# Down projection of an adaLN feed-forward by seven products per pair of batches

**Trace summary.** How to read it: one execution, slowest core, us unless ns; L and a number is a source line. 1 busy time by engine, 2 the same in 40 slices (tenths; PEclk the granted TensorE clock), 3 DMA queues, 4 the chain that set the end, 5 groups by cost and what they waited for, 6 DMA issues and landing times.

```text
span 1702.6 us, 20293 instructions
## 1 busy us (share of the span) xinstructions
PE 1666.6 (98%) x7500; PEld 756.3 (44%) x7500; DVE 1223.8 (72%) x1425; ACT 793.1 (47%) x652; POOL 78.0 (5%) x61
## 2 busy tenths in 40 slices
PE   8998989999999999999999999999999999999999
PEld 3344444444444444444444444444444444444444
DVE  3986788898889987888888888887545534544543
ACT  2565566323333333787878778776212112111110
POOL 1034000000011011000000000000000000000000
PEclk8999999999999999999999999999999999999999
DMA  9662503543566666877777777777665655655752
GB/s 332 232 222 93 187 1 124 198 173 127 185 182 200 200 234 238 312 268 253 256 251 258 256 246 246 258 255 268 231 233 199 231 213 197 251 201 188 272 205 90
DMA packets 102188, 364.66 MB, mean 214 GB/s; under 512 B 11442, under 2 KB 14050, under 8 KB 82418
## 3 DMA queue, kind: packets, MB, share of 16 engines
q1 hardware_dynamic: 93634, 347.15, 58.2%
q10 hardware_dynamic: 8496, 16.78, 2.7%
HBM read 217.72 MB, written 146.17 MB: 214 GB/s over the span
## 4 chain that ended last, share of the span: by engine, by line
PE 80%; DVE 8%; DMA 5%; ACT 3%; issue 2%; SPq 1%; POOL 0%; POOLq 0%; DVEq 0%; ACTq 0%
PE psum L1478 10%; PE psum L1480 10%; PE psum L1479 10%; PE psum L1522 8%; PE psum L1523 7%; PE psum L1524 7%; PE psum L1573 7%; PE psum L1575 7%; PE psum L1574 7%; DMA hmem<-up_scr 4%; PE psum L1399 3%; PE psum L1386 2%; DVE hmax L987 1%; PE psum L1407 1%; DVE hmem L1321 1%
## 5 line engine op out<-in xcount | busy, mean ns | idle before, releaser
L1478 PE MATMUL psum<-hmem 128*128 128x512 f16 x768 | 291.1, 379 | 0.0
L1479 PE MATMUL psum<-hmem 128*128 128x512 f16 x768 | 291.1, 379 | 0.0
L1480 PE MATMUL psum<-hmem 128*128 128x512 f16 x768 | 291.1, 379 | 0.0
L1573 PE MATMUL psum<-hmem 128*128 128x512 f16 x752 | 285.1, 379 | 2.3 <-DVE hmem L1326 2.3
L1574 PE MATMUL psum<-hmem 128*128 128x512 f16 x752 | 285.0, 379 | 0.0
L1575 PE MATMUL psum<-hmem 128*128 128x512 f16 x752 | 285.0, 379 | 0.0
L826 ACT ACTIVATE wgs<-hmem,K 128x2048 int16<-128x2048 f32 x48 | 96.2, 2004 | 389.2 <-DMA hmem<-up_scr 383.0
L1522 PE MATMUL psum<-hmem,wgs 128*128 128x512 f16 x672 | 254.7, 379 | 5.4 <-ACT hmem L694 3.3
L1524 PE MATMUL psum<-hmem,wgs 128*128 128x512 f16 x672 | 254.7, 379 | 0.0
L1523 PE MATMUL psum<-hmem,wgs 128*128 128x512 f16 x672 | 254.7, 379 | 0.0
L1321 DVE SCALAR_TENSOR_TENSOR hmem<-wgs,K 128x2048 int16<-128x2048 int16 x47 | 110.4, 2349 | 87.4 <-ACT wgs L826 85.8
(11 more groups left out here) (165 smaller groups left out, 2065.2 us busy)
## 6 DMA issues: line engine op xcount, KB each, us to landing
gate_scr<-hmem SPq DMA_DIRECT2D x48, 1024.0 KB, 5.0
hmem<-gate_scr SPq DMA_DIRECT2D x48, 1024.0 KB, 7.7
hmem<-up_scr SPq DMA_DIRECT2D x48, 1024.0 KB, 7.4
up_scr<-hmem SPq DMA_DIRECT2D x47, 1024.0 KB, 4.9
hmem<-x_in SPq DMA_DIRECT2D x32, 1024.0 KB, 7.7
wgs<-g_scr SPq DMA_DIRECT2D x48, 512.0 KB, 5.1
hmem<-xT_in SPq DMA_DIRECT2D x16, 1024.0 KB, 5.6
out<-hmem ACTq DMA_DIRECT2D x15, 1024.0 KB, 5.5
```

What stands on the lines that cost most here:

```text
L1478: T.matmul(half[m % 2][:, o, :], hi, ah, start=(kt == 0), stop=False)
L1479: T.matmul(half[m % 2][:, o, :], hi, al, start=False, stop=False)
L1480: last = T.matmul(half[m % 2][:, o, :], lo, ah, start=False, stop=(kt == HK - 1))
L1573: T.matmul(half[u][:, t, :], ah, hi, start=first, stop=False)
```

**Timings so far.**

| what | value |
|---|---|
| median of 3 runs | 1703.66 us (1703.4 to 1704.67) |
| profiled execution, its own time | 1704.42 us |
| its span | 1702.6 us |
| TensorE busy | 1666.6 us (98%) |
| VectorE busy | 1223.8 us (72%) |
| ScalarE busy | 793.1 us (47%) |
| GpSimd busy | 78.0 us (5%) |
| mean granted TensorE clock | 0.993 |

**Reference program.**

```python
x = act_qdq(x)                               # here x is the normed input
up = act_qdq(x @ lpbq_dequant(w_up).T)
gate = act_qdq(x @ lpbq_dequant(w_gate).T)
sig = fixed_qdq_u16(jax.nn.sigmoid(gate))
gate = act_qdq(gate * sig)
o = act_qdq(gate * up)
return o @ lpbq_dequant(w_down).T            # the caller adds its own x to this
```

**Change tried.** The down projection takes the seven-product scheme for pairs of batches, with the output transposed (hidden columns in the partitions, tokens along the free axis), so that weights become the stationary operand. Its weight combinations (7 matrices of 128 x 128 for each of 12 units) are formed by GpSimd during the gate stage (four additions or subtractions more per unit). The chunk's high part is now rounded to a fixed grid, by two ScalarE passes (by VectorE for the first three chunks); the low part is 0.25 x value minus the high part. VectorE forms four combinations per pair and chunk index. Three partial results per pair are copied from PSUM by ScalarE (`carry_out`), added to the residual by GpSimd (`pad`), and finished by VectorE (`result`). Products 1, 6 and 5 accumulate in the same two PSUM banks, with a copy between them; 7 and 4 share two others. The loops of the stage are unrolled. Core of the diff:

```diff
-            def o_chunk(n, p, uses):
-                dve.wait_ge(e_uq, n + 1)
-                V.scalar_tensor_tensor(oq, gin2[p], k("cO"), uq[p], ALU.mult, ALU.mult).then_inc(e_oq, 1)
-                dve.wait_ge(e_oq, n + 1)
-                wait(dve, e_mm, n - 1)
-                V.tensor_copy(o_hi[p], oq).then_inc(e_hi, 1)
-                dve.wait_ge(e_hi, n + 1)
-                V.tensor_tensor(o_lo[p], oq, o_hi[p], ALU.subtract).then_inc(e_split, 1)
...
-                                T.matmul(half[u][:, t, :], ah, hi, start=first, stop=False)
-                                T.matmul(half[u][:, t, :], ah, lo, start=False, stop=False)
-                                last = T.matmul(half[u][:, t, :], al, hi, start=False, stop=end)
...
+            def w_lower(t):
+                if t >= NUH:
+                    p, d = t % 2, t - NUH
+                    pool.wait_ge(prep_w, NG + t + 1)
+                    nc.gpsimd.tensor_tensor(mat(p, 1), mat(p, 6), mat(p, 0), ALU.add).then_inc(prep_s, 1)
+                    nc.gpsimd.tensor_tensor(mat(p, 5), mat(p, 4), mat(p, 6), ALU.subtract).then_inc(prep_s, 1)
+                    pool.wait_ge(prep_s, 4 * d + 1)
+                    nc.gpsimd.tensor_tensor(mat(p, 3), mat(p, 1), mat(p, 4), ALU.subtract).then_inc(prep_s, 1)
+                    pool.wait_ge(prep_s, 4 * d + 3)
+                    nc.gpsimd.tensor_tensor(mat(p, 6), mat(p, 2), mat(p, 3), ALU.subtract).then_inc(prep_s, 1)
+                    src, hi, lo = mats[p], unit_hi[p], unit_lo[p]
+                else:
+                    src, (hi, lo) = prep[t % 2][0], [half_slice(w, t) for w in (wu_hi, wu_lo)]
+                pool.wait_ge(prep_hi, NG + t + 1)
+                nc.gpsimd.tensor_tensor(lo, src, hi, ALU.subtract).then_inc(prep_lo, 1)
...
+            def pad(i, kind):
+                q = 4 * i + kinds.index(kind)
+                pool.wait_ge(x_moved[q % XR], 32 * (q // XR) + 16)
+                pool.wait_ge(d_copy, 6 * i + {"c11": 2, "c21": 4, "c22": 6, "c12": 6}[kind])
+                nc.gpsimd.tensor_tensor(xr[q % XR], xr[q % XR], carry[kind == "c21"], ALU.add).then_inc(d_add, 1)
+            for i in range(B // 2):
+                pad(i, "c11")
+                pad(i, "c21")
+                pad(i, "c22")
+                pad(i, "c12")
...
+            def quant_up(n):
+                act.wait_ge(e_in[n % 2], 32 * (n // 2) + 32)
+                wait(act, e_split, n - 2)
+                nc.scalar.activation(uq[n % 3], pin2[n % 2], ACT.Identity, scale=k("cu")).then_inc(e_uq, 1)
...
+            def upper_o(n):
+                i, u, c = n // 6, n // 3 % 2, n % 3
+                if u == 0 and i >= 2:
+                    act.wait_ge(d_t, dt_count(i - 2, 1, c))
+                    act.wait_ge(p_done[3], used(i - 2, c))
+                if u == 1 and i >= 1:
+                    act.wait_ge(d_t, dt_count(i - 1, 4, c))
+                    act.wait_ge(p_done[1], used(i - 1, c))
+                    act.wait_ge(p_done[2], used(i - 1, c))
+                act.wait_ge(e_oq, n + 1)
+                hi = o_both(n)[:, 0, :]
+                nc.scalar.activation(hi, uq[n % 3], ACT.Identity, scale=1.0 / 64.0, bias=k("mg")).then_inc(e_up, 1)
+                act.wait_ge(e_up, n - 2)
+                nc.scalar.activation(hi, hi, ACT.Identity, scale=16.0, bias=k("mh")).then_inc(e_hi, 1)
+            def carry_out(i, n):
+                k_ = (1, 6, 5)[n]
+                if n == 0:
+                    wait(act, d_add, 4 * i)
+                if n == 1:
+                    wait(act, d_add, 4 * i - 2)
+                if n == 2:
+                    act.wait_ge(d_add, 4 * i + 1)
+                for g in R2:
+                    act.wait_ge(p_done[k_], ready(i, g))
+                    nc.scalar.activation(carry[n == 1][:, g, :], x_bank[:, g, :], ACT.Identity, scale=k("cD")).then_inc(d_copy, 1)
+            act.wait_ge(gg_ok, NCH)
+            for n in range(2, 5):
...
+                    store_out(i - 1, "c12")
+                    store_out(i - 1, "c21")
+                    if more:
+                        upper_o(n0)
+                    carry_out(i, 0)
+                    if more:
+                        upper_o(n0 + 1)
+                        quant_up(n0 + 3)
+                        upper_o(n0 + 2)
+                        quant_up(n0 + 4)
+                        quant_up(n0 + 5)
+                    store_out(i, "c11")
+                carry_out(i, 1)
+                if i == 0:
+                    upper_o(n0)
+                    upper_o(n0 + 1)
+                elif more:
+                    upper_o(n0 + 3)
+                    upper_o(n0 + 4)
+                carry_out(i, 2)
+                if i == 0:
...
+            def quant_o(n):
                 dve.wait_ge(e_uq, n + 1)
-                V.scalar_tensor_tensor(oq, gin2[p], k("cO"), uq[p], ALU.mult, ALU.mult).then_inc(e_oq, 1)
-                dve.wait_ge(e_oq, n + 1)
-                wait(dve, e_mm, n - 1)
-                V.tensor_copy(o_hi[p], oq).then_inc(e_hi, 1)
+                V.scalar_tensor_tensor(uq[n % 3], gin2[n % 2], k("cO"), uq[n % 3], ALU.mult, ALU.mult).then_inc(e_oq, 1)
+            def lower_o(n):
                 dve.wait_ge(e_hi, n + 1)
-                V.tensor_tensor(o_lo[p], oq, o_hi[p], ALU.subtract).then_inc(e_split, 1)
-                dve.wait_ge(e_split, n + 1)
-
...
+            def whole_o(n, parts):
+                dve.wait_ge(e_uq, n + 1)
+                for v in parts:
+                    q, hi, lo = uq[n % 3][:, v], o_both(n)[:, 0, v], o_both(n)[:, 1, v]
...
+            def combine_o(i, n, c):
+                chain, other = t_both(i % 2, c), t_both(1 - i % 2, c)
+                b11, b21 = [o_both(6 * i + c)[:, :, v] for v in halves]
+                b12, b22 = [o_both(6 * i + 3 + c)[:, :, v] for v in halves]
+                dst, a, b, op = {1: (other, b12, b11, ALU.subtract), 2: (chain, chain, b11, ALU.add),
+                                 3: (chain, b22, b12, ALU.subtract), 4: (chain, b21, chain, ALU.subtract)}[n]
+                if n in (1, 3):
+                    dve.wait_ge(e_split, 6 * i + 3 + c + 1)
+                    if i == 0:
+                        dve.wait_ge(p_done[1], used(0, 0))
+                    else:
+                        dve.wait_ge(p_done[4 if n == 1 else 5], used(i - 1, c))
+                if n == 2:
+                    dve.wait_ge(d_t, dt_count(i, 3, c))
+                    dve.wait_ge(p_done[7], used(i, c))
+                if n == 4:
+                    dve.wait_ge(d_t, dt_count(i, 2, c))
+                    dve.wait_ge(p_done[6], used(i, c))
+                V.tensor_tensor(dst, a, b, op).then_inc(d_t, 1)
+            def result(i, kind, parts=(slice(0, 2),)):
+                q = 4 * i + kinds.index(kind)
+                bank, k_ = {"c11": (z_bank, 2), "c22": (y_bank, 7), "c12": (w_bank, 3), "c21": (y_bank, 4)}[kind]
+                dve.wait_ge(d_add, 4 * i + pads.index(kind) + 1)
+                for g in parts:
+                    dve.wait_ge(p_done[k_], ready(i, g.stop - 1))
+                    V.scalar_tensor_tensor(xr[q % XR][:, g, :], bank[:, g, :], k("cD"), xr[q % XR][:, g, :],
+                                           ALU.mult, ALU.add).then_inc(d_out, 1)
+            whole_o(0, halves)
...
+            for i in range(1, B // 2):
+                n0, more = 6 * i + 6, i + 1 < B // 2
+                result(i - 1, "c12")
+                for c in range(CPB):
+                    combine_o(i, 3, c)
+                combine_o(i, 1, 0)
+                combine_o(i, 1, 1)
+                result(i - 1, "c21")
+                combine_o(i, 1, 2)
+                if more:
+                    quant_o(n0)
+                    quant_o(n0 + 1)
+                combine_o(i, 2, 0)
+                if more:
+                    lower_o(n0)
+                combine_o(i, 2, 1)
+                combine_o(i, 2, 2)
+                if more:
+                    quant_o(n0 + 2)
+                    lower_o(n0 + 1)
+                    quant_o(n0 + 3)
+                result(i, "c11")
+                if more:
+                    lower_o(n0 + 2)
+                for c in range(CPB):
+                    combine_o(i, 4, c)
+                if more:
+                    quant_o(n0 + 4)
+                    lower_o(n0 + 3)
+                    quant_o(n0 + 5)
+                    lower_o(n0 + 4)
+                result(i, "c22")
+                if more:
+                    lower_o(n0 + 5)
+            result(B // 2 - 1, "c12")
+            result(B // 2 - 1, "c21", [slice(0, 1), slice(1, 2)])
         @block.tensor
...
+            def down_step(i, k_, c):
+                if k_ in (1, 2, 3):
+                    n, off = 6 * i + 3 * (k_ == 3) + c, 0 if k_ == 1 else CH // 2
+                    if k_ == 1 and n < 2:
+                        pe.wait_ge(e_first, n + 1)
+                    else:
+                        pe.wait_ge(e_split, n + 1)
```

(170 more changed lines are left out.)

269 lines of the change are left out of this document (132 added, 137 removed).

**Estimate beforehand.** TensorE was taken to set the down stage's time. From 1704 us, 62 saved on matmuls, plus 20 lost at the stage's start and 10 in later pairs, gave 1672 us, range 1648 to 1694.

**Outcome.** Change in run time: +6.2%.

The changed kernel takes 1807.05 us (median of 4 runs, 1803.79 to 1815.5) against 1703.53 us: ratio 1.0618, interval 1.0576 to 1.0661. It is slower by 104 us, in two stages. The page of the changed kernel: busy time of TensorE, then its busy tenths and its granted clock (tenths of full speed) in 40 slices.

What follows compares the result with a forecast made beforehand.

Steps and rivals of the forecast that it cites:

- 62 us saved by 288 fewer matmuls: Down stage: seven products need 2016 matmuls instead of 2304, saving 62 us, all on the path if operands arrive.
- No engine is over TensorE by its sum: Down stage, per pair: VectorE some 48 us, ScalarE about 40 us, against 54.5 us of TensorE; but the order binds.
- The extra weight work lies in the gate stage, off the path: Gate stage: forming the extra weight combinations was given no cost in the forecast sum.
- 1 to 2 us in each of seven pairs: Later down-stage pairs: product 6's copy, needed by product 5, queues on ScalarE behind two load-waiting passes; 10 us in all.
- 20 us for the start of the stage: Down stage start: after products 1 and 2, TensorE waits in pieces for chunks 3 to 5, needed by product 7; 20 us.
- The strongest way to the other side: Down stage: load wait before product 5 grows to 8 us per pair, VectorE falls behind; 1723 us; slower given 0.05.

**Why the prediction was wrong.**

The forecast was 1672 us, faster; the measured time is 1807 us. The main cause is order in the queues: in the down stage ScalarE stands at the head of its queue on chunk loads that are only two deep, and behind them stand the copies that TensorE needs and the roundings that VectorE needs for the next loads. With ScalarE's and VectorE's queues in the down stage put in another order, and nothing else changed, the kernel took 1734.75 us, and with the chunk loads left out instead 1726.47 us. The second cause is of the same kind in another stage: the loads of the new weight units in the gate stage, behind the landing of a spill. With the scale rows not loaded again and that wait gone, the kernel took 1761.32 us. No run has the cure of both stages; if the gains add, 1734.75 less 45.7 us gives an estimate of 1689 us, a little under the kernel before.

- **62 us saved by 288 fewer matmuls: right in kind.** TensorE has 7212 matmuls instead of 7500, and where nothing holds it (reordered queues, from the third pair on) a pair takes 54.3 us instead of 62.7. In the kernel as changed the saving was all given back.
- **"No engine is over TensorE by its sum": right.** VectorE was forecast at 48 us per pair, ScalarE at 40; they measured 48.7 and 39.0, in a pair of 65.5 us. The sums said that the pair could run at TensorE's pace, and it did, once the order was changed.
- **"The extra weight work lies in the gate stage, off the path": wrong, 42 us.** The gate stage went from 440 to 482 us. The step gave no price. The additions of GpSimd indeed cost nothing: with them in place, and the row loads and the wait for the spill gone, the stage took 439 us. The loads were not counted. Each of twelve units takes twelve DMAs, where eight halves took nine each before, with two buffers, and from the third on it is loaded only when a spill has landed. VectorE waited 53.8 us for these loads (11.6 before), and TensorE, which was full in that stage, waited for what stood behind in VectorE's order: 23.3 us for evacuations of PSUM and 10.7 us for operands.
- **"1 to 2 us in each of seven pairs" for the copy of product 6: the right wait, sized wrong.** It was 8.9 to 9.5 us in each of the third to seventh pairs, and over those the period was 65.3 to 67.0 us instead of 54.4, some 58 us lost. The prediction gave no working for its 1 to 2 us; it saw the copy behind two passes that wait for loads, but not what those loads wait for. In the trace ScalarE stood 16.8 us on an earlier load of the pair with the rounding of another chunk behind it; VectorE stood 5.5 us for that rounding, and its products behind came late; these free the buffers for the later loads; and the copy stood behind those. That is a ring through three queues, and the wait at its end is not a matter of one load's length. Moving only the copy of product 6 gave 1796.48 us: the wait went to the next link, 8 us for result c22.
- **20 us for the start of the stage: too small.** From the stage's first matmul to the first one of product 5, 144 matmuls of 31 us took 66 us, 35 us lost; from there to product 5 of the second pair 88 us instead of 54, another 34. The wait that was forecast, for the second batch's chunks, was 14.7 us, with 3.3 us more for the third chunk. Not in the forecast were the copy of product 6 in these two pairs (8.2 and 13.1 us) and result c21 of the first pair (15.2 us). Of the 69 us the chunk loads explain about 27 (154.7 us to product 5 of the second pair, 127.8 without the loads). The wait of 15 us for result c21, which VectorE forms after the low parts of the second pair's chunks, was in each of the four runs that changed the down stage; an order of the first pair without it was not tried, so the cause of that part is read from the order and not shown by a run.
- **The strongest way to the other side** was named as 8 us before product 5 in each pair with VectorE falling behind, 1723 us, and given a small chance. The 8 us was right; VectorE did not fall behind. The gate stage's 42 us and the larger start were not in that case either, which is why even it stopped 84 us short.

By stretches of the down stage: 62 us of matmuls saved; lost against matmuls alone 35 (to the first product 5), 34 (to the second), 58 (the next five periods) and 5 us (the end), 132 in all, where the old down stage lost 504 less 2304 x 0.216, about 7. So 125 - 62 = 63 us for this stage, with 40 us by which the gate stage ends later and 2 us between up and down: the 106 us between the two profiled spans.

**What to carry to other kernels.**

A forecast by busy sums tells only what is possible; when an engine with spare time feeds the one that is full, follow its queue in program order and ask at every wait for a load what stands behind it, and whether that load's own issue waits on something behind it. Put the copies that free an accumulator, and work that another engine waits for, ahead of work that waits for loads. Work "in another stage" is off the path only if its loads are: here VectorE's wait for them became a wait of TensorE, for which VectorE also evacuates PSUM.

**What the runs showed of the hardware that was not expected.**

One DMA for four broadcast groups of rows landed later than eight small ones. With 4 x 32 x 512 in one access pattern VectorE's product started 8.3 us after the issue of the last such load (694.32 to 702.59); in the changed kernel, with loads of 32 partitions each, it started 3.4 us after the issue of the first of the last four (682.21 to 685.61). The Trainium skill, "DMA: Bandwidth & Descriptors", section "Why a DMA increments its semaphore by 16 and not by 1", says that a DMA spreads over the largest number of engines up to 16 that divides the slowest dimension of both patterns, which here, by that rule, would be 4 instead of 16. These times agree with that; no run isolates it.

VectorE's instructions on two inputs and GpSimd's additions hold each other up. VectorE in one stretch of the changed kernel, a low part and two combinations, then two combinations alone:

```profile
1569.87 2.29 DVE L1491 SCALAR_TENSOR_TENSOR hmem<-wgs,hmem 128x2048 f16<-128x2048 int16 x1 [5.53 <-ACT hmem L953]
1572.07 4.51 DVE L1534 TENSOR_TENSOR hmem<-hmem 128x2048 f16<-128x2048 f16 x2
...
1587.77 2.35 DVE L1534 TENSOR_TENSOR hmem<-hmem 128x2048 f16<-128x2048 f16 x2
```

and GpSimd in the same stretch:

```profile
1571.13 3.24 POOL L677 TENSOR_TENSOR hmem<-hmem,wgs 128x1024 f32<-128x1024 f32 x1 [27.70 <-ACT wgs L966]
...
1593.61 2.35 POOL L677 TENSOR_TENSOR hmem<-hmem 128x1024 f32<-128x1024 f32 x1 [19.24 <-ACT hmem L966]
```

Alone, two combinations take 2.35 us and an addition 2.35 us. Side by side they took 4.51 and 3.24. The Trainium skill, "SBUF — State Buffer", section "SBUF: two separate sides", says that the two engines share a pair of ports under an exclusive lock, also when VectorE reads two inputs from SBUF; the rows agree. The addition, begun at 1571.13 while the low part was running, ended 2.21 us after the low part did (1572.16 to 1574.37), about its length alone; and the two combinations, begun at 1572.07, ended 2.21 us after the addition (1576.58), about theirs. Here it cost nothing: in the reordered run the same additions ran and the pair took 54.3 us.

The clock adds to a wait. After a wait of 9 us for the copy the first matmuls started 0.43 us apart instead of 0.216 for about 3 us (from 1527.76 to 1530.68 us seven of them), the lower of the two levels, 1.2 instead of 2.4 GHz; the granted clock of such a pair was 0.91 to 0.94, and 1.00 in the reordered run, where TensorE had no gap.
